# Router logits on four column strips of TensorE in bf16, with GpSimd making two of the parts, and wider matmuls in the experts

### Which function is being tuned?

```python
x = layernorm(h)                            # 128 x 126 tokens, C = 256
a = relu(x @ rW1 + rb1)                     # 256 -> 1024
a = relu(a @ rW2 + rb2)                     # 1024 -> 1024
scales = softmax(a @ rW3 + rb3)             # 1024 -> 8 experts
topk_scales, topk_experts = top_k(scales, 2)
# each expert takes at most 19 tokens of a sequence, in order
dispatched = ...                            # (8, 128, 19, 256)
hh = relu(dispatched @ eW1 + eb1)           # 256 -> 1024
eout = hh @ eW2 + eb2                       # 1024 -> 256
out = sum(topk_scales * eout[of each token])
h = h + out
```

### Which lines change?

In the router the second layer's activations are kept as three bf16 parts in place of two fp32r parts. VectorE makes the first part and the float32 rest, GpSimd the two lower parts. The last weight matrix is split into three bf16 parts of 8 columns, padded with 8 zeros to 32, and chunk k of the contraction writes partitions 32 (k mod 4) onward of the result. ScalarE copies all 128 partitions, and a float32 matmul with a folding matrix takes the place of the transpose and adds the strips and parts. The logits move from behind the eighth tile of layer 1 to behind the fourth, their transpose and the start of the choice to in front of layer 2. In the experts the high and low parts of the second weights lie side by side, so that one matmul of 512 columns takes the place of two of 256, and VectorE adds the two halves. Some buffers change their place in SBUF.

```diff
-        a2_hi = moving("a2_hi", HC, side="right")
-        a2_lo = moving("a2_lo", HC, side="right")
-        w["w3"] = sb("w3", [P, HC, 2 * E], F32R, side="right")
+        a2_part = [moving(f"a2_part{n}", HC, BF16, side="right") for n in range(3)]
+        a2_rest = moving("a2_rest", 2, F32, side="right")
...
+            def low_parts(g):
+
+                wait_apart(pool, logT_done, g, passed_pool)
+                for t in range(NT):
+                    m = g * NT + t + 1
+                    rest = a2_rest[:, t % 2]
+                    wait_apart(pool, lo_ready, g * TILES + NT + t + 1, passed_pool)
+                    pool.tensor_copy(a2_part[1][:, t], rest).then_inc(a2_mid_ready, 1)
+                    wait(pool, a2_mid_ready, m)
+                    pool.tensor_tensor(a2_part[2][:, t], rest, a2_part[1][:, t], ALU.subtract).then_inc(a2_low_ready, 1)
...
             def copy_logT(g):
                 wait(act, logT_done, g + 1)
-                act.copy(logT[:], ps_l[0:2 * E, 0:GT]).then_inc(logT_copied, 1)
+                act.copy(logT[:], ps_l[:, 0:GT]).then_inc(logT_copied, 1)
...
                 if route:
-                    relus(g, 0, range(NT))
+                    relus(g, 0, range(4))
                     copy_logT(g - 1)
+                    relus(g, 0, range(4, NT))
+                    exps(g - 1)
...
+                    else:
+                        m = g * NT + t + 1
+                        rest = a2_rest[:, t % 2]
+                        dve.tensor_copy(a2_part[0][:, t], relu[:, t % RELU]).then_inc(hi_ready, 1)
+                        dve.wait_ge(hi_ready, n + 1)
+                        wait(dve, a2_low_ready, m - 2)
+                        dve.tensor_tensor(rest, relu[:, t % RELU], a2_part[0][:, t], ALU.subtract).then_inc(lo_ready, 1)
...
-                ch.step(dve.tensor_tensor(logit[:], logit_ps[:, :, 0:E], bias, ALU.add))
-                ch.step(dve.tensor_tensor(logit[:], logit_ps[:, :, E:2 * E], logit[:], ALU.add))
+                ch.step(dve.tensor_tensor(logit[:], logit_ps, bias, ALU.add))
...
-                splits(g, 1, [0])
+                    dve.reduce_sum(fold[:], w["ident"][:].rearrange("p (n e) -> p e n", e=E), AX).then_inc(w3_ready, 1)
                 if route:
                     choose(g - 1)
-                splits(g, 1, [1])
+                splits(g, 1, [0])
...
-                wait(pe, lo_ready, (g + 1) * TILES)
+                wait(pe, a2_low_ready, (g + 1) * NT)
                 wait(pe, rows_copied, PIECES * g)
-                for k in range(HC):
-                    pe.matmul(ps_l[0:2 * E, 0:GT], w["w3"][:, k, :], a2_hi[:, k], start=(k == 0), stop=False)
-                    last = pe.matmul(ps_l[0:E, 0:GT], w["w3"][:, k, 0:E], a2_lo[:, k], start=False, stop=(k == HC - 1))
+                for i in range(HC // 4):
+                    for part in range(3):
+                        for j in range(4):
+                            k = 4 * i + j
+                            last = pe.matmul(ps_l[32 * j:32 * (j + 1), 0:GT], w["w3"][:, k, :], a2_part[part][:, k],
+                                             start=(i == 0 and part == 0), stop=(i == HC // 4 - 1 and part == 2))
                 last.then_inc(logT_done, 1)
...
-                    last = pe.transpose(ps_r[0:T, b * 2 * E:(b + 1) * 2 * E], logT[:, b * T:(b + 1) * T],
-                                        w["ident"][0:2 * E, 0:2 * E])
+                    last = pe.matmul(ps_r[0:T, b * E:(b + 1) * E], logT[:, b * T:(b + 1) * T], fold[:],
+                                     start=True, stop=True)
...
-                layer(g, 0, range(NT))
+                layer(g, 0, range(4))
                 if route:
                     logits(g - 1)
+                layer(g, 0, range(4, NT))
+                if route:
+                    transpose_logits(g - 1)
...
-                    dve.tensor_tensor(out[:, r], ps_o[r][:, 0:C], b2[:, q], ALU.add).then_inc(out_ready, 1)
+                    dve.tensor_tensor(out[:, r], ps_o[r][:, C:2 * C], b2[:, q], ALU.add).then_inc(low_added, 1)
+                    wait(dve, low_added, e * CAP + j * SPT + r + 1)
+                    dve.tensor_tensor(out[:, r], ps_o[r][:, 0:C], out[:, r], ALU.add).then_inc(out_ready, 1)
...
-                        last = matmul3(pe, ps_o[r][:, 0:C], a_hi[s][:, k, rows_at], a_lo[s][:, k, rows_at],
-                                       w2_hi[q][:, k], w2_lo[q][:, k], k == 0, k == HC - 1)
+                        pe.matmul(ps_o[r][:, 0:2 * C], a_hi[s][:, k, rows_at],
+                                  w2[q][:, k].rearrange("p h c -> p (h c)"), start=(k == 0), stop=(k == HC - 1))
+                        last = pe.matmul(ps_o[r][:, 0:C], a_lo[s][:, k, rows_at], w2_hi[q][:, k], start=False,
+                                         stop=(k == HC - 1), skip_group_check=True)
```

More of the change, by code:

```diff
@@ L727, in phase_router @@
         x2_rest = sb("x2_rest", [T, GB, C])
-        rows = sb("rows", [P, CC, E, GB, CAP])
+        w["w3"] = sb("w3", [P, HC, 32], BF16)
+        w3_rest = sb("w3_rest", [P, HC, E])
+        fold = sb("fold", [P, E])
+        key = sb("key", [T, GB, E])
+        w["rb1"], w["rb2"], w["rb3"] = (sb(n, [P, size]) for n, size in (("rb1", HC), ("rb2", HC), ("rb3", E)))
         onehot = sb("onehot", [T, GB * E, CAP], BF16)
-        logT = sb("logT", [2 * E, GT])
+        logT = sb("logT", [P, GT])
         logit = sb("logit", [T, GB, E])
@@ L754, in phase_router @@
         xT_lo = moving("xT_lo", CC)
-        a2_hi = moving("a2_hi", HC, side="right")
-        a2_lo = moving("a2_lo", HC, side="right")
-        w["w3"] = sb("w3", [P, HC, 2 * E], F32R, side="right")
+        a2_part = [moving(f"a2_part{n}", HC, BF16, side="right") for n in range(3)]
+        a2_rest = moving("a2_rest", 2, F32, side="right")
+        rows = sb("rows", [P, CC, E, GB, CAP], side="right")
         relu = moving("relu", RELU, F32, side="right")
-        key = sb("key", [T, GB, E], side="right")
-        w["rb1"], w["rb2"], w["rb3"] = (sb(n, [P, size], side="right") for n, size in (("rb1", HC), ("rb2", HC), ("rb3", E)))
         ps_m = [ctx.enter_context(nc.psum_tensor(f"ps_m{n}", [P, 512], F32)) for n in range(MM)]
@@ L766, in phase_router @@
         ps_r = ctx.enter_context(nc.psum_tensor("ps_r", [P, 512], F32))
-        logit_ps = ps_r[0:T, 0:GB * 2 * E].rearrange("p (b e) -> p b e", b=GB)
-        pos_ps = ps_r[0:T, GB * 2 * E:GB * 3 * E]
+        logit_ps = ps_r[0:T, 0:GB * E].rearrange("p (b e) -> p b e", b=GB)
+        pos_ps = ps_r[0:T, GB * E:GB * 2 * E]
         h1_in = sem("c_h1_in")
@@ L789, in phase_router @@
         lo_ready = sem("lo_ready")
+        a2_low_ready = sem("a2_low_ready")
+        a2_mid_ready = sem("a2_mid_ready")
+        w3_chain = sem("w3_chain")
         logT_done = sem("logT_done")
@@ L804, in phase_router @@
         passed_pe = sem("c_passed_pe")
+        passed_pool = sem("c_passed_pool")
         small_in = sem("small_in")
@@ L824, in phase_router @@
         TILES = 2 * NT
-        ROUTE_STEPS = 19
+        ROUTE_STEPS = 18
         PIECES = GB * CC
@@ L935, in _ @@
                 w2_low(pool, k)
+            def low_parts(g):
[7 more added lines that the diff above has]
+                    pool.tensor_tensor(a2_part[2][:, t], rest, a2_part[1][:, t], ALU.subtract).then_inc(a2_low_ready, 1)
+            low_parts(0)
+            with pool.Fori(1, NG) as g:
+                low_parts(g)
         @block.scalar
@@ L1000, in turn @@
                     w2_high(range(4, HC))
-                    act.wait_ge(w2_ready, HC)
-                    act.copy(w["w3"][:, :, 0:E], raw3[:]).then_inc(hi_done, 1)
                     left_gone(act, 5)
[L1004 to L1007, removed]
+                relus(g, 1, range(4))
                 if route:
@@ L1068, in splits @@
             def splits(g, layer, tiles):
-                hi, lo = (a1_hi, a1_lo) if layer == 0 else (a2_hi, a2_lo)
                 for t in tiles:
@@ L1075, in splits @@
                         wait(dve, logT_done, g)
[L1076 to L1079, removed]
+                    if layer == 0:
+                        dve.tensor_copy(a1_hi[:, t], relu[:, t % RELU]).then_inc(hi_ready, 1)
+                        dve.wait_ge(hi_ready, n + 1)
+                        dve.tensor_tensor(a1_lo[:, t], relu[:, t % RELU], a1_hi[:, t].bitcast(F32), ALU.subtract)\
+                           .then_inc(lo_ready, 1)
+                    else:
+                        m = g * NT + t + 1
+                        rest = a2_rest[:, t % 2]
+                        dve.tensor_copy(a2_part[0][:, t], relu[:, t % RELU]).then_inc(hi_ready, 1)
+                        dve.wait_ge(hi_ready, n + 1)
+                        wait(dve, a2_low_ready, m - 2)
+                        dve.tensor_tensor(rest, relu[:, t % RELU], a2_part[0][:, t], ALU.subtract).then_inc(lo_ready, 1)
             def rest_of_x2(g):
@@ L1145, in turn @@
                         w2_low(dve, k)
```

(34 more changed lines are left out.)

### What does the profiler show before the change?

How to read it: one execution, slowest core, us unless ns; L and a number is a source line. 1 busy time by engine, 2 the same in 40 slices (tenths; PEclk the granted TensorE clock), 3 DMA queues, 4 the chain that set the end, 5 groups by cost and what they waited for, 6 DMA issues and landing times. The chain is left out here.

```text
span 3493.3 us, 50877 instructions
## 1 busy us (share of the span) xinstructions
PE 3327.7 (95%) x17587; PEld 2804.3 (80%) x17587; DVE 1830.8 (52%) x4119; ACT 1017.6 (29%) x1813; POOL 493.6 (14%) x382
## 2 busy tenths in 40 slices
PE   8888599999999999999999999997999999999988
PEld 6767578787887878788787887875999999999876
DVE  6861254455545445554544555454666656665432
ACT  3562323233232323323233232322222222222211
POOL 3900100000000000000000000002334432343110
PEclk9999799999999999999999999998999999999987
DMA  4469502011021211102121111203211222111498
GB/s 126 138 173 247 169 24 51 25 45 30 25 50 25 50 25 40 35 25 50 25 50 25 36 39 25 50 13 94 66 61 54 78 78 79 54 50 55 104 274 247
DMA packets 242499, 253.67 MB, mean 73 GB/s; under 512 B 82018, under 2 KB 207924, under 8 KB 240356
## 3 DMA queue, kind: packets, MB, share of 16 engines
q1 hardware_dynamic: 224374, 243.67, 25.1%
q10 hardware_dynamic: 17950, 8.46, 0.8%
q0 software_dynamic: 80, 0.26, 0.0%
HBM read 146.18 MB, written 106.17 MB: 72 GB/s over the span
## 5 line engine op out<-in xcount | busy, mean ns | idle before, releaser
L86 PE MATMUL ps_m<-a_hi,w_hi 128*128 128x504 f32 x2048 | 808.1, 395 | 20.2 <-DVE w_lo L834 20.2
L88 PE MATMUL ps_m<-a_hi,w_lo 128*128 128x504 f32 x2048 | 796.8, 389 | 0.0
L87 PE MATMUL ps_m<-a_lo,w_hi 128*128 128x504 f32 x2048 | 795.9, 389 | 0.0
L960 ACT ACTIVATE relu<-ps_m,rb 128x504 f32<-128x504 f32 x512 | 349.0, 682 | 1192.6 <-PE ps_m L88 1192.6
L1076 DVE CAST a_hi<-relu 128x504 fp32r<-128x504 f32 x512 | 221.6, 433 | 783.9 <-ACT relu L960 777.2
L86 PEld LDWEIGHTS ps_m<-a_hi,w_hi 128*128 128x128 f32 x2048 | 385.6, 188 | 102.5 <-DVE w_lo L834 20.6
L88 PEld LDWEIGHTS ps_m<-a_hi,w_lo 128*128 128x128 f32 x2048 | 385.3, 188 | 80.6
L1448 POOL CAST d_x_hi<-d_rows 128x512 fp32r<-128x512 f32 (+1 forms) x78 | 102.1, 1336 | 2451.5 <-DVE d_x_lo L1530 1985.6
L87 PEld LDWEIGHTS ps_m<-a_lo,w_hi 128*128 128x128 f32 x2048 | 385.7, 188 | 75.5
L1490 ACT ACTIVATE d_relu<-ps_d,d_b 128x512 f32<-128x512 f32 (+1 forms) x320 | 213.7, 668 | 627.6 <-PE ps_d L88 524.0
L1078 DVE TENSOR_TENSOR a_lo<-relu,a_hi 128x504 fp32r<-128x504 f32 x512 | 350.1, 684 | 17.6
(11 more groups left out here) (241 smaller groups left out, 4490.8 us busy)
## 6 DMA issues: line engine op xcount, KB each, us to landing
rows_scratch<-rows SPq DMA_DIRECT2D x32, 608.0 KB, 7.7
slots_scratch<-d_out SPq DMA_DIRECT2D x152, 128.0 KB, 1.7
d_rows<-rows_scratch SPq DMA_DIRECT2D x7, 2432.0 KB, 8.7
w_raw<-in_L_ffn_eW SPq DMA_DIRECT2D x16, 1024.0 KB, 8.0
e_slots<-slots_scratch SPq DMA_DIRECT2D x64, 256.0 KB
h_scratch<-xn SPq DMA_DIRECT2D x64, 252.0 KB
rows_in<-kern_scratch SPq DMA_DIRECT2D x32, 504.0 KB
c_h<-h_scratch SPq DMA_DIRECT2D x32, 504.0 KB
```

The lines of the kernel that those rows point to most:

```text
L86: pe.matmul(out, w_hi, x_hi, start=start, stop=False)
L87: pe.matmul(out, w_hi, x_lo, start=False, stop=False)
L88: return pe.matmul(out, w_lo, x_hi, start=False, stop=stop)
L960: act.activation(relu[:, t % RELU], ps_m[t % MM][:, 0:GT], ACT.Relu, bias=bias[:, t:t + 1]).then_inc(relu_done, 1)
```

### What were the times without the change?

| | |
|---|---|
| Time, median of 3 runs | 3490.53 us (3486.22 to 3490.74) |
| The profiled execution, its own time | 3495.11 us, span 3493.3 us |
| TensorE matmul busy | 3327.7 us, 95% of the span |
| TensorE weight load busy | 2804.3 us, 80% |
| VectorE busy | 1830.8 us, 52% |
| ScalarE busy | 1017.6 us, 29% |
| GpSimd busy | 493.6 us, 14% |
| 500 to 2100 us (router): TensorE busy, granted clock | 1600 of 1600 us, 1.00 |
| 2500 to 3200 us (experts): TensorE busy, granted clock | 698 of 700 us, 1.00 |

### What did the forecast say?

TensorE was taken to bound router and experts, so only removed matmul stream counts: 3490 less 50 in the router and 15 in the experts is 3425 us. Predicted 3426 us, range 3405 to 3455.

### Faster or slower?

Run time went down by 1.7%.

The changed kernel takes 3431.05 us, the median of 4 runs (3425.51 to 3433.46), against 3490.16 us before: a ratio of 0.9831, 95% interval 0.9814 to 0.9848. It is 59 us faster. The profiled execution has a span of 3431.5 us, 61.8 us under that of before.

A forecast was written before the change was run, and what follows sets the result against it.

The forecast's parts named there:

- the gather's pace of 73 ns a matmul: Router logits: the gather's bf16 matmuls pass at 73 ns, weights included; at that pace 24 take 1.75 us, about 1.6 expected.
- the floor of 1.3 us that I had named: Router logits: if the four strips stream together, 24 matmuls take at least six times 0.21 us, 1.3 us.
- The fold: Router: the four transposes, 0.42 us a group, become true fp32 matmuls with 128x126 weights, an estimated 0.4 us more.
- my 50 over the whole stage: Router: net saving of 1.6 us a group in 32 groups, 50 us.
- The new waits: Router: activation chain of about 4.2 us plus handoffs fits in four first-layer tiles, 5.4 us, so waits should not bite.
- my bound: Router: two GpSimd passes of at most 1.2 us each, by its 1024-column subtraction of 2.4 us.
- a saving of 1.6 us for this group too: Router: net 1.6 us saved in each of 32 groups, the last included.
- the term that was too large: Experts: three 256-column matmuls, 0.358 us, become one of 512 and one of 256, 0.346; 15 us over 1216 places.
- The danger that I had named: Router: strips do not stream together, 24 matmuls take 5.4 us, 70 us more, 3545 us in all; slower 0.07.

### Why was the prediction right?

The forecast was 3426 us, range 3405 to 3455; the measured time is 3431 us.

**What bounds it.** The forecast was that TensorE alone sets both stages, so that only removed matmul stream counts. That was right. TensorE is busy in every microsecond from 500 to 2050 before and after. Putting the routing chain back at its old places left the router at 1925.6 us, what the changed kernel has, and giving GpSimd's work to VectorE left the kernel at 3430 us, although VectorE then had 185 us more to do in that stretch.

**The main cause: four strips stream at once.** The logits, whose 24 matmuls of 504 columns take 1.39 us from first to next start and 1.59 with the gaps around them, took 3.65 us in 16 matmuls before. That is 2.06 us less in a group, 64 us in the 31 groups of the router's stretch, of which the fold gives 10 back. I had expected 1.6 for the 24, from the gather's pace of 73 ns a matmul. That this met 1.59 is in part luck: the 24 pass at 1.39 / 24 = 58 ns a piece, near the floor of 1.3 us that I had named, and the 0.2 us of longer distances around them, which I had left out, made up the difference. The cause is that matmuls on different 32-column strips run at the same time, up to eight in flight by the profile, and not bf16 or the narrow weights: with all 24 on one strip they took 5.20 us and the kernel 3561 us, 70 us slower than before; on two strips 2.66 us and 3474 us. The Trainium skill, TensorEngine Tiling (Array Packing), section Theoretical Speedup, gives up to 4 times where the small dimension is 32 or less; this case, whose weights have 32 columns, agrees, with 5.20 / 1.39 = 3.7 times. All these matmuls are bf16; whether the 16 fp32r matmuls of before would stream side by side on four strips was not tried.

**The fold.** I put the float32 matmul that replaces the transposes at 0.4 us a group more; it was 0.34, 0.89 against 0.55. I had taken only the transposes' busy time of 0.42 and left out the gaps beside them. Net the router gives 1.72 us a group; 54 us against my 50 over the whole stage, of which 31 groups make 53.

**The new waits.** Relu, cast, subtraction and two GpSimd passes were put at 4.2 us plus handoffs, under the 5.4 us that TensorE has for four tiles. Measured from the end of the last tile's stream (1323.27) to GpSimd's end (1327.47) it is 4.2 us, handoffs in it, and 1.35 us are left before the logits start. GpSimd's passes were shorter than my bound (0.60 and 1.20, not 1.2 each), which paid for the handoffs. Once the waits do bite, and the forecast had nothing for it: behind the last group no tiles cover the chain. TensorE sat idle for 3.94 us before these logits, in place of 1.95, and the clock granted to it was then 0.50, which is 1.2 GHz, in place of 1.00. So the 24 matmuls were busy for 2.71 us and the fold for 1.87, in place of 1.46 and 0.94 in the other groups. From the start of the last tile's last matmul to VectorE's first step on the logits 9.63 us pass in place of 7.28, and the stretch from the router to the experts grew by 1.9 us. The forecast counted a saving of 1.6 us for this group too.

**The experts: the term that was too large.** I forecast 15 us from three matmuls of 256 columns becoming one of 512 and one of 256, 0.358 us becoming 0.346. The trace has 10.5 us less in the stage, of which the matmuls of the second layer make 9.8, and the experts' part alone took 3478 us, 12 less than before. The step that was off: I added the distance of 512 columns, as it stands among equals (0.227), to that of 256 among equals (0.119). Alternating, the pair takes 0.353 us in four tiles of five, and 0.347 only in the fifth. What makes the difference of 0.006 us was not tried and stays open. It does not follow the load on GpSimd and VectorE: the shorter pairs stand where GpSimd is busy for 8.5 of 11.1 us and VectorE for 4.3, the longer ones both where the two are busy for 10.0 and 11.2 of 11.3 us and where they are busy for 0 and 4.5.

The forecast sum of 3425 us was 6 us too low. By the two traces the experts miss 4.5 us, the stretches behind the router and behind the experts add 1.9 and 1.8, the router gives 4 more than forecast, and the start comes 1 earlier; the remaining 3 us are within the spread of the executions (3425.5 to 3433.5). The 1.8 behind the experts need no cause in the change: that stretch varies by 9 us between profiles in which its code is the same. The danger that I had named, strips that do not stream together at 3545 us, is what the kernel with all 24 on one strip shows: 3561, of which 9 us are its slower fold.

### What carries over to other kernels?

When TensorE has no gap, price a change by start-to-start distances in the stretch where it acts; busy times of other engines, the place of a chain that already has room, and help from an idle engine are worth nothing there, as far as these runs can measure. A product with few output columns costs a full stream of its moving columns, so independent pieces of it on the four 32-column strips, taken in turn, cost nearly a quarter: 24 streams of 504 columns in 1.39 us, against 5.20 on one strip. Keep the strips in turn in program order (2.70 us with six on one strip behind one another), count the gaps on both sides (0.2 us), and pay for folding the strips. Price the last group by itself: nothing covers its longer chain, and TensorE may come out of the wait at half the clock (1.9 us here).

### What did the runs show of the hardware?

- Matmuls of one strip behind one another did not wait for the end of the strip before: the 24 took 2.70 us and not 5.2, with up to six in flight, where one strip alone never has more than two. If only the two matmuls at the border of two strips went side by side, 24 would take about 4.6 us (an estimate, 21 x 0.217). TensorE seems to start matmuls of a later strip while those of an earlier one are still in line; which start first was not measured.
- The fold got slower with fewer partitions: four float32 matmuls over 128 partitions take 0.79 us to the next start, over 64 or 32 partitions 0.97. The distance in front grows too, so that the detour costs 1.34 us from the matmul before to the second one behind over 128 partitions, and 1.63 or 1.64 over 64 or 32.
- While GpSimd worked, VectorE's cast took 0.76 us instead of 0.42 and its subtraction of two SBUF tensors 1.51 instead of 0.68; the longest such subtraction in the run with GpSimd idle was 0.686. The Trainium skill, SBUF — State Buffer, section SBUF: two separate sides, says that a VectorE instruction with two SBUF inputs and a GpSimd instruction that reads SBUF share one pair of ports, which the first to start holds for its whole length. The trace agrees in kind: the long subtraction ends 0.54 us after GpSimd's, a little less than the 0.68 that it takes by itself. It cost no time, since VectorE was not the bound: with GpSimd idle in the router the kernel took 3430 us, the same.
- The granted clock behind the last group was 0.50 after TensorE had sat idle for 3.94 us, and 1.00 after it had sat idle for 1.95 us in the kernel before. At 0.50 the 24 strip matmuls took 2.71 us against 1.46 busy us at 1.00.
- One matmul of 512 columns in turn with one of 256 takes 0.353 or 0.347 us a pair, constant within a tile and recurring at the same tile of every expert.
